# Splitting a wait on the key matrix, moving two score-buffer fills and a wait on the queries in a gated cross-attention and mixture-of-experts kernel

## The chip, the cores and the metric

The kernel runs on one core of one Trainium2 chip. The metric is the device time of one execution in microseconds. The kernel before ran three times: 523.16 us is the median, 522.91 and 524.99 us are the lowest and the highest. A further execution was profiled; all rows in this text come from that one.

## The reference

Two sequences of 1,024 tokens with 256 features each attend to a context of 77 rows, and pass through a mixture of eight experts. The biases and the reshapes into 16 heads of 16 features are left out here:

```
qn = layernorm(x)
q, k, v = qn @ Wq.T + bq, ctx @ Wk.T + bk, ctx @ Wv.T + bv
scores = where(mask, q @ k.T / 4, -10000)          # per head: 1024 x 77
x = x + tanh(g_xattn) * (softmax(scores) @ v @ Wo.T + bo)
xn2 = layernorm(x)
top_v, top_i = top_k(xn2 @ gate_w.T, 2); probs = softmax(top_v)
x = x + tanh(g_ffn) * sum over the 2 experts of prob * (silu(xn2 @ wg.T) * (xn2 @ wu.T)) @ wd.T
```

## The kernel before, in words

The 2,048 tokens are 16 tiles of 128 (`NT`), four tiles to a group (`GT`, `NG` = 4). There are three stages. The prologue normalises the tiles, turns them on TensorE, and projects queries (`project_q`), keys (`project_k`) and values (`project_v`). The attention stage takes one tile per step. The expert stage gathers each expert's tokens from HBM and runs them through its three matrices; it takes well over half of the time.

Every engine has an instruction stream of its own, written out by hand, and the streams meet at semaphores. A wait at the head of a stream holds back all that stands behind it on that engine, so the order around the change is the order of the statements.

Keys: `project_k` (L862) writes both sequences' keys. VectorE copies them with the bias (`take_k`, L1193) and counts `dve_c` up to `DVE_KT`. Then the block matrix `kbd` is built, which spreads the keys by head: VectorE multiplies the two halves of sequence 0 (L1201), GpSimd the two halves of sequence 1 (L475). All four multiplications count the one semaphore `kbd_done`. TensorE waits for all four (L1020) before the scores of tile 0, though tiles 0 to 7 belong to sequence 0 and read VectorE's half alone.

Score buffers: a tile's 16 x 77 scores go into `s_sb`, which GpSimd first fills with -10000 (`fill`, L480). VectorE then copies in the scores that the mask lets through (`masked`, L1239), and takes the row maxima (`maxima`, L1256). GpSimd subtracts these (`subtract`, L486), ScalarE takes the exponential (`exps`, L661), TensorE turns the result in ten pieces into banks 3, 4 and 5 (`probs_t`, L903), ScalarE copies it back (`probs`, L644), and TensorE multiplies by the values (`values`, L975).

Prologue order on TensorE, after the keys: `attend(0)` with tile 0's scores, pieces of `project_q` and `project_v`, `attend(1)`, and the rest of the queries up to `project_q(3, 1)`. Then come several waits, among them one for all of the queries (`q_done`, L1032), and `attend(2)`, whose first work is `probs_t(0)`. The queries' products lie in banks 5 and 6; VectorE's `take_q` (L1186) empties them. ScalarE copies tile 2's queries with `place_q(2, 0)` (L632), which waits for all queries too.

Prologue order on GpSimd: constants, the reciprocal square roots (L467, L469), the two `kbd` products, `fill(0, 0)` and `fill(1, 1)` (L527, L528), a wait for VectorE's `gbo` (`DVE_GBO`, L531), the bias additions `add_bias` (L536) with `subtract` of tiles 0 and 1 between them, three writes that prepare `xrow`, and the attention steps.

Of the kernel before, what the change touches and what calls it, by code (L numbers as in the profile page):

```python
# [12 lines left out]
ALU = mybir.AluOpType  # L13
# [3 lines left out]
P = 128  # L17
B, S, D = 2, 1024, 256
NH, DK, NK = 16, 16, 77
KP = 80  # L20
NE, FI = 8, 1024
KC = D // P
HC = NH // KC
# [3 lines left out]
NG = NT // GT  # L27
# [5 lines left out]
NEG_FILL = -10000.0  # L33
# [26 lines left out]
def has(t, back):  # L60

    return not isinstance(t, int) or 0 <= t - back < NT

def moe_block(nc, x, ctx_t, mask, g_x, g_f, w_qkv_t, w_o_t, b_cols, bo, gate_t, wg_t, wu_t, wd_t, out):
# [3 lines left out]
    with ExitStack() as ctx:  # L69
# [3 lines left out]
        def old(name, shape, dt=F32):  # L73
            return early.enter_context(nc.sbuf_tensor(name, shape, dt))

        def sem(name):
            return ctx.enter_context(nc.semaphore(name))
# [31 lines left out]
        s_sb = [old(f"s_sb{n}", [P, NH, KP]) for n in range(2)]  # L109
# [14 lines left out]
        blk = old("blk", [P, HC])  # L124
# [93 lines left out]
        dve_c = sem("dve_c")  # L218
        act_c = sem("act_c")
        k_done = sem("k_done")  # L220
        kbd_done = sem("kbd_done")
        v_done = sem("v_done")
        v_taken = sem("v_taken")

# [7 lines left out]
        q_done = sem("q_done")  # L232
# [3 lines left out]
        fill_done = sem("fill_done")  # L236
# [172 lines left out]
        def _(pool):  # L409
            n_c = [0]  # L410

            def step(ins):
                n_c[0] += 1
                ins.then_inc(pool_c, 1)
# [54 lines left out]
                pool.tensor_tensor(shift[:, tiles], minus[:, tiles], rstd[:, tiles], ALU.mult).then_inc(shift_done, GT)  # L469

            pool.wait_ge(dve_c, DVE_KT)
            for c in range(KC):
                k0 = (KC + c) * HC * KP
                pool.tensor_tensor(kbd[:, k0:k0 + HC * KP].rearrange("p (h k) -> p h k", h=HC),  # L475
                                   kt[:, c, KP:2 * KP].unsqueeze(1).to_broadcast([P, HC, KP]),
                                   blk[:, :].unsqueeze(2).to_broadcast([P, HC, KP]), ALU.mult).then_inc(kbd_done, 1)

            def fill(t, u):  # L480
                if has(t, 2):
                    pool.wait_ge(sub_done, t - 1)
                    pool.sem_inc(pool_go, 1)
                pool.memset(s_sb[u][:, :, 0:NK], NEG_FILL).then_inc(fill_done, 1)
# [39 lines left out]
                if has(t, 4):  # L524
                    scale(t - 4, u)

            fill(0, 0)  # L527
            fill(1, 1)  # L528

            pool.wait_ge(dve_c, DVE_GBO)  # L531

# [11 lines left out]

            pool.wait_ge(q_ps, KC * NG)
            pool.wait_ge(v_done, B)
            pool.wait_ge(kbd_done, B * KC)
            step(pool.memset(xrow[:, :, :, TOK_COL + 1:ROW], 0.0))
            for k in range(2):
                step(pool.iota(xrow[:, k, :, TOK_COL:TOK_COL + 1].bitcast(I32), [[S, B], [1, TPB], [0, 1]],  # L550
# [43 lines left out]
            with pool.Fori(SP_PADS, NE) as e:  # L594
                n = pool.value_load(cnt_i[0:1, bass.ds(e, 1)], min_val=0, max_val=NTOK)
# [252 lines left out]
        def _(pe):  # L848
# [38 lines left out]
            def project_q(g, c, b=None, chunks=((), ())):  # L887
                pe.wait_ge(xnt_done, GT * g + GT)
                if g > 0:
                    pe.wait_ge(q_done, 2 * g - (1 - c))  # L890
                for k in range(KC):
                    mm = pe.matmul(ps[5 + c][:, :], lhsT=w_qkv[:, 0, k, c * P:(c + 1) * P],
                                   rhs=xnt[:, k, g * GT * P:(g + 1) * GT * P], start=(k == 0), stop=(k == KC - 1))
                    if k == KC - 1:
                        mm.then_inc(q_ps, 1)
                    for j in chunks[k]:
                        project_v(b, j)
                if g < NG - 1:
                    for t in range(2):
                        xn_t((g + 1) * GT + 2 * c + t, t)  # L900

            def probs_t(t, u):  # L903
                pe.wait_ge(exp_done, t + 1)
                for n, (bank, chunks) in enumerate(((3, (0, 1, 2, 3)), (4, (4, 5, 6, 7)), (5, (8, 9)))):
                    if n == 2 and has(t, 2):
                        pe.wait_ge(x2_done, t - 1)
                    if has(t, 1):
                        pe.wait_ge(pt_done, 3 * t)
                    for i, j in enumerate(chunks):  # L910
                        mm = pe.transpose(ps[bank][:, i * P:(i + 1) * P], p_sb[u][:, j * P:(j + 1) * P], ident[:, :])  # L911
                    mm.then_inc(pt_ps, 1)
# [71 lines left out]
            def attend(t, g, r, b_scores, b_values):  # L984
                u = r % 2
                if has(t, 2):
                    probs_t(t - 2, u)
                if has(t, 0) and has(t, 1):
                    pe.wait_ge(s_copied, t)
                if r == 2 and has(t, 2 * GT):  # L990
                    ranks(g - 2, ps[2])
                if has(t, 5):
                    if r == 1 and has(t, 2 * GT):
                        pe.wait_ge(lg_copied, g - 1)
                    logits(t - 5, 1 - u, (r - 5) % GT)
                if has(t, 0):
                    scores(t, u, b_scores, g - 1 if r == 2 and has(t, 2 * GT) else None)
                if has(t, 4):
                    route_t(t - 4, u)
                if has(t, 3):  # L1000
                    out_t(t - 3, 1 - u)
                if has(t, 2):
                    if has(t, 3):
                        pe.wait_ge(on_done, t - 2)
                    values(t - 2, u, b_values)
                if has(t, 3):
                    project_o(t - 3, 1 - u)
# [9 lines left out]
            pe.wait_ge(dve_c, DVE_CTX)  # L1017
            project_k()
            project_q(1, 0, 0, ((0,), (1,)))
            pe.wait_ge(kbd_done, B * KC)  # L1020
            attend(0, 0, 0, 0, 0)
            project_q(1, 1, 0, ((2,), (3, 4)))
            attend(1, 0, 1, 0, 0)
# [5 lines left out]
            pe.wait_ge(v_taken, B * HCH)  # L1029
            pe.wait_ge(pool_c, POOL_CONSTS)  # L1030
            pe.wait_ge(in_rest, IN_REST)
            pe.wait_ge(q_done, KC * NG)  # L1032
            for t in range(2, 2 * GT):
                attend(t, t // GT, t % GT, 0, 0)
            with pe.Fori(2, NG) as g:
# [3 lines left out]
            for t in (NT - 2, NT - 1):  # L1039
                probs_t(t, t % 2)  # L1040
                if t == NT - 2:
                    logits(t - 3, 1, GT - 1)
                else:
                    pe.wait_ge(xn2t_done, t - 2)
                out_t(t - 1, 1 - t % 2)
                pe.wait_ge(on_done, t)
                values(t, t % 2, 1)
                project_o(t - 1, 1 - t % 2)
                if t == NT - 2:
                    route_t(t - 2, t % 2)  # L1050
                    pe.wait_ge(s_copied, NT)
                    ranks(NG - 2, ps[2], True)
# [94 lines left out]
        def _(dve):  # L1147
# [45 lines left out]
            def take_k():  # L1193
                dve.wait_ge(k_done, 1)
                for c in range(KC):
                    step(dve.tensor_scalar(kt[:, c, :], ps[0][:, c * B * KP:(c + 1) * B * KP], bc[:, 1, c:c + 1],
                                           None, ALU.add))
                assert n_c[0] == DVE_KT
                settle()
                for c in range(KC):  # L1200
                    dve.tensor_tensor(kbd[:, c * HC * KP:(c + 1) * HC * KP].rearrange("p (h k) -> p h k", h=HC),  # L1201
                                      kt[:, c, 0:KP].unsqueeze(1).to_broadcast([P, HC, KP]),
                                      blk[:, :].unsqueeze(2).to_broadcast([P, HC, KP]), ALU.mult).then_inc(kbd_done, 1)

            def take_v(b):
# [18 lines left out]
            for r in range(0, 192, KP):  # L1225
                n = min(NK, 192 - r)
# [4 lines left out]
            moments(3)  # L1231
            take_q(0)
            take_k()
            dve.wait_ge(in_rest, IN_REST)
            dve.wait_ge(act_c, 1)
# [371 lines left out]
```

## Time and profile before

| what | us |
|---|---|
| median of three runs | 523.16 |
| lowest, highest | 522.91, 524.99 |
| the profiled execution, its time | 522.45 |
| its span, first to last instruction | 520.8 |

TensorE is busy for 468.9 us of the span, VectorE for 335.6, ScalarE for 264.8 and GpSimd for 205.2. The prologue runs to about 47 us, the attention to about 182 us, the experts to the end. In rows of a timeline a line has the start in us, the duration in us, the engine, the line of the kernel, the operation, what is written and read, and the count; a bracket at its end is the idle time of the engine just before and what ended it. A line that merges several instructions spans from the first's start to the last's end. PEld is TensorE's loading of weights, which runs beside its products.

### The profile page before, as it was taken

The numbers are of one execution on the slowest core, as the hardware profiler recorded it, in microseconds if no ns is written. First come the engines' busy times: TensorE is split into PE (matmuls) and PEld (weight loads), VectorE is DVE, ScalarE is ACT, GpSimd is POOL, SyncE is SP. The second block draws the span as 40 slices with busy tenths as digits, with TensorE's granted clock in tenths as the row PEclk, the third lists the DMA queues.
The fourth block names the chain that finished last, engine by engine and source line by source line (L and its number), as shares of the span: only waits on it lengthen the run. The fifth ranks groups of instructions, "written<-read, shape, count | busy, mean of one in ns | idle before, by whom it ended". The sixth has DMA issues, their size and how long they took to land.

```text
span 520.8 us, 11137 instructions
## 1 busy us (share of the span) xinstructions
PE 468.9 (90%) x3340; PEld 431.5 (83%) x3341; DVE 335.6 (64%) x856; ACT 264.8 (51%) x586; POOL 205.2 (39%) x207
## 2 busy tenths in 40 slices
PE   0998989999999488999999999999999999999970
PEld 0565777787888388989999999999999999999960
DVE  4785776785877477458468468469468469454450
ACT  2544576565665464455356456456456356443430
POOL 6396545558777563123033033033133132132033
PEclk9999999999999689999999999999999999999995
DMA  8940000008111525956435435435535531331221
GB/s 276 340 138 1 1 0 2 2 11 321 75 42 53 138 103 138 331 69 178 111 45 172 115 45 169 112 44 169 116 44 169 118 41 12 37 36 20 32 24 16
DMA packets 64129, 50.34 MB, mean 97 GB/s; under 512 B 50304, under 2 KB 58368, under 8 KB 60768
## 3 DMA queue, kind: packets, MB, share of 16 engines
q1 hardware_dynamic: 53872, 22.91, 17.7%
q0 software_dynamic: 7488, 10.35, 10.5%
q10 hardware_dynamic: 2736, 16.68, 9.3%
q8 instruction: 16, 0.26, 0.2%
q14 instruction: 17, 0.14, 0.1%
HBM read 33.82 MB, written 16.62 MB: 97 GB/s over the span
## 4 chain that ended last, share of the span: by engine, by line
PE 47%; DVE 3%; DMA 3%; issue 3%; SPq 3%; POOL 1%; ACT 1%; DVEq 0%; POOLq 0%; ACTq 0%
PE ps L1078 31%; PE ps L1088 14%; PE ps L1101 2%; SPq L361 2%; DVE w_lo L1505 1%; DMA xs_t<-xs 1%; POOL xs L504 1%; DMA xs<-pad_rows 1%; POOL out L589 1%; DMA xs<-big,slot 1%; DVE ht L1484 1%; DMA meta_t<-xs 1%; DVE y L1498 1%; ACT sg L766 0%; ACT xt L757 0%
## 5 line engine op out<-in xcount | busy, mean ns | idle before, releaser
L1078 PE MATMUL ps<-xt,w_hi 128*128 128x282 f32 x1024 | 196.7, 296 | 6.0 <-ACT xt L757 2.2
L589 POOL DMA_INDIRECT out<-y,idx x48 | 74.4, 1551 | 228.5 <-DVE y L1498 220.7
L1078 PEld LDWEIGHTS ps<-xt,w_hi 128*128 128x128 f32 x1024 | 155.2, 191 | 8.6 <-ACT xt L757 3.2
L1088 PE MATMUL ps<-ht,w_hi 128*128 128x282 f32 x512 | 118.9, 293 | 0.8 <-DVE ht L1484 0.8
L1078 PE MATMUL ps<-xt,w_lo 128*128 128x282 f32 x512 | 108.7, 294 | 0.0
L1479 DVE TENSOR_TENSOR hid<-sg,ps 128x282 f32<-128x282 f32 x128 | 57.3, 447 | 65.5 <-ACT sg L766 64.0
L766 ACT ACTIVATE sg<-ps 128x282 f32<-128x282 f32 x128 | 52.0, 407 | 87.3 <-PE ps L1078 85.5
L1088 PEld LDWEIGHTS ps<-ht,w_hi 128*128 128x128 f32 x512 | 88.3, 189 | 1.5 <-DVE ht L1484 1.5
L1484 DVE TENSOR_TENSOR ht<-hid,ht 128x282 fp32r<-128x282 f32 x128 | 57.7, 451 | 38.5 <-ACT ht L770 36.4
L1078 PEld LDWEIGHTS ps<-xt,w_lo 128*128 128x128 f32 x512 | 82.4, 190 | 0.0
L770 ACT CAST ht<-hid 128x282 fp32r<-128x282 f32 x128 | 54.9, 429 | 45.2 <-DVE hid L1479 45.1
L1088 PE MATMUL ps<-ht,w_lo 128*128 128x282 f32 x256 | 75.2, 294 | 0.0
L490 POOL TENSOR_TENSOR p_sb<-s_sb,mx 128x1280 f32<-128x1280 f32 x16 | 37.3, 2330 | 37.1 <-DVE mx L1260 28.5
L1505 DVE TENSOR_TENSOR w_lo<-w_raw,w_hi 128x1024 fp32r<-128x1024 f32 x42 | 51.2, 1218 | 0.0
L1088 PEld LDWEIGHTS ps<-ht,w_lo 128*128 128x128 f32 x256 | 48.1, 188 | 0.0
L777 ACT CAST w_hi<-w_raw 128x1024 fp32r<-128x1024 f32 x42 | 43.7, 1041 | 0.0
L504 POOL DMA_INDIRECT xs<-big,slot x32 | 33.6, 1052 | 18.4 <-DVE slot L1353 10.7
L980 PE MATMUL ps<-vb,pt 128*128 128x136 f32 (+1 forms) x320 | 39.9, 280 | 1.1 <-ACT pt L649 1.1
L980 PEld LDWEIGHTS ps<-vb,pt 128*128 128x128 f32 x320 | 38.2, 190 | 1.5 <-issue 1.5
L1245 DVE COPY_PREDICATED s_sb<-mask_now,ps 128x462 f32<-128x462 uint8 x32 | 20.4, 694 | 24.7 <-PE ps L951 24.6
L649 ACT COPY pt<-ps 128x512 f32<-128x512 f32 (+1 forms) x48 | 22.3, 520 | 19.6 <-PE ps L911 19.5
L944 PE MATMUL ps<-kbd,q_now 128*128 128x480 f32 x64 | 29.4, 582 | 1.3 <-POOL kbd L475 1.3
(163 smaller groups left out, 580.7 us busy)
## 6 DMA issues: line engine op xcount, KB each, us to landing
w_raw<-in_wg_t ACTq DMA_DIRECT2D x5, 1024.0 KB, 4.8
w_raw<-in_wu_t ACTq DMA_DIRECT2D x5, 1024.0 KB, 4.8
w_raw<-in_wd_t ACTq DMA_DIRECT2D x5, 1024.0 KB
xs_t<-xs SPq DMA_DIRECT2D x136, 36.0 KB, 2.2
xs<-pad_rows SPq DMA_DIRECT2D x12, 297.0 KB, 8.7
w_raw<-in_wg_t SPq DMA_DIRECT2D x3, 1024.0 KB, 7.4
w_raw<-in_wu_t SPq DMA_DIRECT2D x3, 1024.0 KB, 10.9
w_raw<-in_wd_t SPq DMA_DIRECT2D x3, 1024.0 KB
```

Source lines behind the costliest of these rows:

```text
L490: pool.tensor_tensor(p_sb[u][:, :].rearrange("p (h k) -> p h k", h=NH), s_sb[u][:, :, :], mx[u][:, :].unsqueeze(2).to_broadcast([P, NH, KP ...
L504: pool.indirect_dma_start(xs, bass.IndirectOffsetOnAxis(ap=slot[:, k, t:t + 1], axis=0), xrow[:, k, t, :], None)\
L589: pool.indirect_dma_start(out_rows, bass.IndirectOffsetOnAxis(ap=idx[0:TC, c:c + 1], axis=0), y[0:TC, c, :], None, bounds_check=NTOK - 1, ...
L766: act.activation(sg[:, i % 2, :], ps[2 * (i % 2)][:, 0:TR], ACT.Silu).then_inc(silu_done, 1)
L770: act.copy(ht[:, 0, i, :], hid[:, i % 2, :]).then_inc(ht_hi, 1)
L777: act.copy(w_hi[1 - u][:, k, cols], w_raw[:, k, cols]).then_inc(split_hi, 1)
L980: mm = pe.matmul(ps[6][:, c * HC * VW:(c + 1) * HC * VW], lhsT=pt[u][:, c * HCH + j, :], rhs=vb_flat[:, bass.ds(v0, HC * VW)], start=(j == ...
L1078: mm = pe.matmul(ps[2 * (i % 2) + m][:, 0:TR], lhsT=w[:, m, k * FI + i * P:k * FI + (i + 1) * P], rhs=xt[:, part, k, :], start=(k == 0 and ...
L1088: mm = pe.matmul(ps[4 + c][:, 0:TR], lhsT=w[:, 2, j * D + c * P:j * D + (c + 1) * P], rhs=ht[:, part, j, :], start=(j == 0 and part == 0 a ...
L1479: dve.tensor_tensor(hid[:, i % 2, :], sg[:, i % 2, :], ps[2 * (i % 2) + 1][:, 0:TR], ALU.mult)\
L1484: dve.tensor_tensor(ht[:, 1, i, :], hid[:, i % 2, :], ht[:, 0, i, :].bitcast(F32), ALU.subtract)\
L1505: dve.tensor_tensor(w_lo[1 - u][:, k, cols], w_raw[:, k, cols], w_hi[1 - u][:, k, cols].bitcast(F32), ALU.subtract).then_inc(split_lo, 1)
```

## The change

`kbd_done` becomes two semaphores: `kbd0_done` for VectorE's two products, `kbd1_done` for GpSimd's two. Tile 0's scores wait for `kbd0_done` alone; `kbd1_done` is waited for ahead of `attend(2)`. GpSimd fills both score buffers ahead of its wait for the keys, not after its products. The wait for all queries leaves the place ahead of `attend(2)`, and stands in `probs_t(0)` ahead of its third bank (bank 5, pieces 8 and 9).

```diff
             # GpSimd
+            for u in range(2):
+                pool.memset(s_sb[u][:, :, 0:NK], NEG_FILL).then_inc(fill_done, 1)
             pool.wait_ge(dve_c, DVE_KT)
             for c in range(KC):
...
-                                   blk[:, :].unsqueeze(2).to_broadcast([P, HC, KP]), ALU.mult).then_inc(kbd_done, 1)
+                                   blk[:, :].unsqueeze(2).to_broadcast([P, HC, KP]), ALU.mult).then_inc(kbd1_done, 1)
...
-            fill(0, 0)
-            fill(1, 1)
...
-            pool.wait_ge(kbd_done, B * KC)
+            pool.wait_ge(kbd0_done, KC)
+            pool.wait_ge(kbd1_done, KC)
             step(pool.memset(xrow[:, :, :, TOK_COL + 1:ROW], 0.0))
             # TensorE, probs_t
                     if n == 2 and has(t, 2):
                         pe.wait_ge(x2_done, t - 1)
+                    if isinstance(t, int) and t == 0 and n == 2:
+                        pe.wait_ge(q_done, KC * NG)
             # TensorE, prologue
             project_q(1, 0, 0, ((0,), (1,)))
-            pe.wait_ge(kbd_done, B * KC)
+            pe.wait_ge(kbd0_done, KC)
             attend(0, 0, 0, 0, 0)
...
             pe.wait_ge(in_rest, IN_REST)
-            pe.wait_ge(q_done, KC * NG)
+            pe.wait_ge(kbd1_done, KC)
             for t in range(2, 2 * GT):
                 attend(t, t // GT, t % GT, 0, 0)
             # VectorE, take_k
-                                      blk[:, :].unsqueeze(2).to_broadcast([P, HC, KP]), ALU.mult).then_inc(kbd_done, 1)
+                                      blk[:, :].unsqueeze(2).to_broadcast([P, HC, KP]), ALU.mult)\
+                        .then_inc(kbd0_done, 1)
```

## Rows read from the trace of the kernel before

**Rows 1.** The page, second part: TensorE's granted clock in 40 slices, in tenths.

```profile
PEclk9999999999999689999999999999999999999995
```

**Rows 2.** The page, fourth part: the chain that ended last, shares by line.

```profile
PE ps L1078 31%; PE ps L1088 14%; PE ps L1101 2%; SPq L361 2%; DVE w_lo L1505 1%; DMA xs_t<-xs 1%; POOL xs L504 1%; DMA xs<-pad_rows 1%; POOL out L589 1%; DMA xs<-big,slot 1%; DVE ht L1484 1%; DMA meta_t<-xs 1%; DVE y L1498 1%; ACT sg L766 0%; ACT xt L757 0%
```

**Rows 3.** Timeline, 22 to 29 us: the key matrix and tile 0's scores.

```profile
22.61 0.68 DVE L1196 TENSOR_SCALAR big<-ps,bc 128x160 f32<-128x160 f32 x2 [0.77 <-PE ps L865]
...
23.33 0.83 DVE L1201 TENSOR_TENSOR kbd<-big,blk 128x640 f32<-128x640 f32 x1
...
23.37 3.69 POOL L475 TENSOR_TENSOR kbd<-big,blk 128x640 f32<-128x640 f32 x2 [3.90 <-DVE big L1196]
...
24.07 1.88 DVE L1201 TENSOR_TENSOR kbd<-big,blk 128x640 f32<-128x640 f32 x1
...
25.18 0.60 PE L851 MATMUL ps<-ident,xn 128*128 128x128 f32 x4
...
25.87 1.34 DVE L1236 TENSOR_SCALAR gbo<-gbo,tg 128x256 f32<-128x256 f32 x1
...
27.01 2.36 POOL L484 MEMSET s_sb<- 128x1232 f32 x2
...
27.11 1.88 PE L944 MATMUL ps<-kbd,q_now 128*128 128x480 f32 x4 [1.34 <-POOL kbd L475]
```

**Rows 4.** Timeline, 29 to 37 us: what follows on GpSimd and VectorE.

```profile
29.33 4.16 POOL L536 TENSOR_TENSOR x_all<-x_all,gbo 128x256 f32 x6
...
31.45 1.49 DVE L1260 TENSOR_REDUCE mx<-s_sb 128x16 f32<-128x1280 f32 x1
...
33.44 2.34 POOL L490 TENSOR_TENSOR p_sb<-s_sb,mx 128x1280 f32<-128x1280 f32 x1
...
34.88 1.63 DVE L1218 COPY vb<-bm 128x40 f32<-128x40 f32 x2
```

**Rows 5.** Timeline, 41 to 51 us: the last queries and the first attention step.

```profile
41.42 0.65 ACT L620 COPY big<-ps 128x256 f32<-128x256 f32 x2 [1.81 <-PE ps L851]
...
42.12 3.70 PE L892 MATMUL ps<-big 128*128 128x512 f32 x8 [0.52 <-ACT big L620]
...
45.86 0.75 DVE L1189 TENSOR_SCALAR qt<-ps,bc 128x512 f32<-128x512 f32 x1 [0.97 <-PE ps L892]
...
46.64 0.41 ACT L637 COPY q_now<-qt 128x256 f32<-128x256 f32 x1 [4.58 <-DVE qt L1189]
...
46.86 1.28 PE L911 MATMUL ps<-ident,p_sb 128*128 128x128 f32 x10 [1.04 <-POOL big L550]
...
47.98 1.78 PE L944 MATMUL ps<-kbd,q_now 128*128 128x480 f32 x4
48.06 1.34 ACT L649 COPY pt<-ps 128x512 f32<-128x512 f32 x3
...
50.13 2.48 PE L980 MATMUL ps<-vb,pt 128*128 128x136 f32 x20
...
50.49 1.27 DVE L1245 COPY_PREDICATED s_sb<-mask_now,ps 128x462 f32<-128x462 uint8 x2 [3.88 <-PE ps L951]
```

**Rows 6.** Waits, 50 to 170 us: waiter, releaser, us in total, times, longest.

```profile
POOL p_sb L490 <- DVE mx L1260: 27.3, 10, 6.0
DVE s_sb L1245 <- PE ps L951: 22.1, 12, 3.9
...
PEld ps L911 <- DVE x_all L1266: 6.9, 10, 1.2
```

**Rows 7.** Timeline and chain that ended last, 185 to 227 us: start, us, what.

```profile
185.10 0.96 POOL L504 DMA_INDIRECT xs<-big,slot  x1 [6.29 <-DVE slot L1353]
...
221.26 5.32 DMA xs_t<-xs
```

**Rows 8.** Busy time in stretches, core 0: engines' busy us (count), then PEclk, DMA share, GB/s.

```profile
176.00:182.00 6.00, 2.02 (x16) 1.44 (x16) 3.36 (x17) 1.43 (x4) 2.19 (x3) 0.50 0.67 173
182.00:186.50 4.50, 4.47 (x20) 4.50 (x21) 2.56 (x14) 2.91 (x6) 1.10 (x2) 0.54 0.36 146
186.50:200.00 13.50, 11.76 (x91) 11.53 (x90) 12.48 (x31) 8.96 (x17) 8.61 (x7) 1.00 0.25 84
```

More of the change, by code:

```diff
@@ L220, in moe_block @@
         k_done = sem("k_done")
-        kbd_done = sem("kbd_done")
+        kbd0_done = sem("kbd0_done")
+        kbd1_done = sem("kbd1_done")
         v_done = sem("v_done")
```

## The prediction

> **What bounds the kernel now.** I read the page's clock line first, then the chain that ended last, then the timeline around the three edits, then the waits of the attention stage. None of the edits touches an expert instruction. They can pay only by bringing forward the moment at which everything behind the prologue begins. So two questions decide: how much earlier does the prologue's chain run, and does the rest move with it?
>
> In the prologue TensorE is the one that is kept waiting. It ended its last transposes at 25.18 + 0.60 = 25.78 us, sat idle for 1.34 us and began tile 0's scores at 27.11, released by GpSimd's half of the key matrix [rows 3]. That half ends at 23.37 + 3.69 = 27.06, so from a semaphore to TensorE it takes 0.05 us. VectorE's half, which alone is read by tile 0, ended at 24.07 + 1.88 = 25.95 [rows 3]. At the end of the prologue TensorE stops once more, for 1.04 us, before tile 0's first transposes at 46.86 [rows 5]. The profile names a GpSimd instruction as releaser, but TensorE waits there for none that is late. VectorE's last copy of queries ends at 45.86 + 0.75 = 46.61, which fits the wait for all queries [rows 5].
>
> **The change, part by part.**
>
> *Scores wait for VectorE's keys alone.* TensorE can begin at 25.95 + 0.05 = 26.00, where it began at 27.11. That is 1.11 us. The bounds: at most 1.33, since it is busy until 25.78; at the least 0, if VectorE's half comes as late as GpSimd's. I take 1.11, as both ends come straight from rows.
>
> Does that reach 42 us? From 27.11 on TensorE's queries, values, transposes and tile 1's scores follow one another. Its only other stop is 0.52 us at 42.12, on ScalarE's copies, and ScalarE had itself waited 1.81 us for TensorE before these [rows 5]. A string of work that waits for itself moves as a whole: the last query product now ends at 42.12 + 3.70 = 45.82, then at 44.71.
>
> *Fills ahead of the keys.* GpSimd sits idle for 3.90 us before its key products, which start at 23.37 [rows 3]. So it is free at 19.47, and the two fills, 2.36 us together, end at 21.83. That leaves 1.54 us before the keys come: the fills cost nothing and delay nothing. If that cover went, each microsecond of overrun would push the key products and the bias additions, but not tile 0's scores. They issue no DMA, and pass two products and the wait for `gbo`, which ends at 25.87 + 1.34 = 27.21 [rows 3]. The bias additions, 4.16 us for six, begin near 27.26 where they began at 29.33, and end near 31.4 [rows 4]. The subtraction of tile 0 then waits for VectorE's maxima instead: these end at 31.45 + 1.49 = 32.94, now 31.83, so it starts near 31.9 and not at 33.44 [rows 4], 1.55 us earlier. One follow-up is friendly: VectorE's two small copies at 34.88 take 1.63 us while GpSimd subtracts [rows 4], and get out sooner. None of this is on TensorE's string, whose next dates with VectorE move by the same 1.11. I put 0 on this part by itself. Its bounds are 0 and 0.2: without it, tile 0's exponential would hold ScalarE's next copy up by a little, as it could start no sooner than 33.44 + 2.34 = 35.78.
>
> *The wait for the queries, moved into the third bank.* Eight of ten transposes need only banks 3 and 4. After the first edit TensorE is free at 44.71. The ten turns take 47.98 - 46.86 = 1.12 us to the scores behind them [rows 5], so from 44.76 they would be over at 45.88; the last copy of queries ends at 46.61 - 1.11 = 45.50 and hardly holds the third bank up. Behind them stand tile 2's scores, which need ScalarE's copy of that tile's queries. That copy still waits for all queries, and ends at 46.64 + 0.41 - 1.11 = 45.94. So the scores begin at 45.99 where they began at 47.98: 1.99 us earlier, 0.88 of it from this edit. What is late next is ScalarE, whose copies of the turned tile ended at 48.06 + 1.34 = 49.40 and follow its query copy and a weight cast; they move by 1.11 only, to 48.29. The products with the values began at 50.13, behind the scores [rows 5]. Behind the scores they could now start at 45.99 + 2.15 = 48.14, behind ScalarE's copies at 48.34. The later one counts: 1.79 us in all, 0.68 from this edit. VectorE's masked copies at 50.49 follow the scores and move by 1.99, to 48.50. The bounds of this edit are 0, if ScalarE sets the pace, and 1.04, the whole stop. I take 0.68, the smaller of what TensorE and VectorE gain, as later steps wait for both.
>
> *The new waits.* TensorE's wait for GpSimd's keys ahead of `attend(2)` asks for what was done at 27.06, near 44.7: nothing. GpSimd's two waits in place of one, ahead of the writes to `xrow`, are as old: nothing. VectorE's wait for the fills asks for 21.83: nothing.
>
> **The sum.** 1.11 + 0 + 0.68 = 1.79 us, say 1.8. Attention carries it on: GpSimd waits there for VectorE, VectorE for TensorE, TensorE for VectorE [rows 6], in a ring, and no wait in that list is for a DMA. The first send of rows for the last group of tiles, at 185.10, is released by VectorE's slots [rows 7], so it moves too, and the expert stage with it. The profiled execution took 522.45, so it becomes 520.65. It lies 0.71 below the median of the runs, and on the median's level the forecast is 523.16 - 1.8 = 521.4 us, which is 0.34% faster. About 0.5%, 2.6 us, is what a measurement of this kernel can tell from no change, so my likeliest case counts as the same.
>
> **The rivals.**
>
> *The order at the shared port.* VectorE's first key product took 0.83 us and its second 1.88, while GpSimd's two together took 3.69 [rows 3]. This looks like taking turns: V to 24.15, G, V to 25.95, G to 27.06, and `gbo` only then. A turn of GpSimd is then (3.69 - 0.78 - 0.80) / 2 = 1.05 us. VectorE starts first, by 0.04 us. If GpSimd came first, VectorE's second product would end at 23.33 + 2 x 1.05 + 2 x 0.83 = 27.09, the first term would be gone, and 0.7 would be left: 522.5 us. For it speaks the small margin; against it, that GpSimd waits idle for the same semaphore as before. I give it 0.06. The Trainium skill, "SBUF — State Buffer", section "Who interferes with whom", says of VectorE and GpSimd that issue order decides who blocks, and that the loser blocks for the whole instruction; the 1.88 us agree with that.
>
> *ScalarE sets the pace.* If attention's ring is led by the engine that gains least, the last edit brings nothing: 1.11 us, 522.05. For it, that ScalarE's first steps all hang on the last queries; against it, that ScalarE waits for others in the ring and is waited for in few places. I give it 0.10.
>
> *The tail takes it back.* In the tail the chain runs through transfers, one of which took 5.32 us [rows 7]. If such a transfer meets other traffic at another moment, 1 to 2 us can go, and the sum is about nil: 523.1 us. Against it, that all issues there move together. 0.08.
>
> *A longer low clock, the case on the slower side.* From 176 to 182 us TensorE is busy for a third of the time and its granted clock is 0.50, the lower level of 1.2 GHz; it is 0.54 until 186.5 and full after that [rows 8]. In the low stretch 21 weight loads went through in 4.5 us, or 4.67 per us, and in the next 13.5 us 90, or 6.67 [rows 8]. If the earlier start shifted the work against the clock so that it rose at 202 and not at 186.5, 103 loads would need 22.1 us and not 15.5. Of these 6.6 us about 2.0 vanish in TensorE's idle time [rows 8]; with the gain taken off, 2.8 are left: 526.0 us. It decides from about 201 us on; a rise before that stays within the bound or is hidden. Nothing in the trace says that the rise would not follow the work as it does now, so 0.04.
>
> **How the numbers follow.** The forecast has 0.72, the rivals 0.06, 0.10, 0.08 and 0.04. The terms at their upper ends give 1.33 + 1.04 = 2.37, or 520.8; a low run, as the lowest is 0.25 below the median, makes it 520.5. The port, ScalarE and the tail lie between 522 and 523.2, so the range goes from 520.4 to 523.3 and leaves out the clock and odd scatter. No case is faster by over 2.6 us, but the three runs spread over 2.1 us and the forecast lies 0.8 from that edge: 0.10 faster. Slower is the clock case: 0.04. The same: 0.86.
>
> **What would show it.** Right: tile 0's scores near 26.0, with the idle time before them down to about 0.2; fills between 19.5 and 21.9; the subtraction of tile 0 near 31.9; tile 0's first transposes near 44.8 and tile 2's scores near 46.0; the products with the values near 48.3; the first send of the last group near 183.3. Wrong: key products of VectorE that end near 27.1, ScalarE copies that gain less than 1.1, a tail whose first expert products start as late as before, or a clock that stays low beyond 190 us.

## The result and the profile after

The first measurement gave 519.95 us (median of 8 runs, 519.12 to 520.57) against 523.03 us for the kernel before (median of 8, 522.28 to 525.47): a ratio of 0.9941 with a 95% interval of 0.9922 to 0.9960. That is 3.1 us, where 1.8 were forecast, and the median lies 0.45 us below the range. The profiled execution took 519.92 us, its span is 518.3 us.

The first fence is the timeline of the changed kernel; its lines answer to [rows 3 to 5]. Line numbers have moved by up to 4, and the fills stand at a line of their own, L474.

```profile
19.16 2.21 POOL L474 MEMSET s_sb<- 128x1232 f32 x2
...
22.35 0.68 DVE L1199 TENSOR_SCALAR big<-ps,bc 128x160 f32<-128x160 f32 x2 [0.78 <-PE ps L866]
...
23.06 2.62 DVE L1204 TENSOR_TENSOR kbd<-big,blk 128x640 f32<-128x640 f32 x2
23.11 3.69 POOL L478 TENSOR_TENSOR kbd<-big,blk 128x640 f32<-128x640 f32 x2 [1.73 <-DVE big L1199]
...
25.74 1.88 PE L947 MATMUL ps<-kbd,q_now 128*128 128x480 f32 x4 [0.23 <-DVE kbd L1204]
...
27.31 4.16 POOL L536 TENSOR_TENSOR x_all<-x_all,gbo 128x256 f32 x6 [0.51 <-ACT xn L616]
...
31.63 2.33 POOL L493 TENSOR_TENSOR p_sb<-s_sb,mx 128x1280 f32<-128x1280 f32 x1 [0.16 <-DVE mx L1264]
...
44.28 1.45 PE L914 MATMUL ps<-ident,p_sb 128*128 128x128 f32 x10
44.48 0.75 DVE L1192 TENSOR_SCALAR qt<-ps,bc 128x512 f32<-128x512 f32 x1 [0.96 <-PE ps L893]
...
45.27 0.41 ACT L638 COPY q_now<-qt 128x256 f32<-128x256 f32 x1 [4.58 <-DVE qt L1192]
...
45.82 1.85 PE L947 MATMUL ps<-kbd,q_now 128*128 128x480 f32 x4
46.68 1.33 ACT L650 COPY pt<-ps 128x512 f32<-128x512 f32 x3
...
48.07 2.12 PE L983 MATMUL ps<-vb,pt 128*128 128x136 f32 x16
```

TensorE's stop before tile 0's scores shrank from 1.34 us [rows 3] to 0.23, released by VectorE. Its stop before tile 0's transposes, 1.04 us [rows 5], is gone: the transposes begin while the queries' last copy is still to come. The fills lie in GpSimd's idle time, which is 1.73 us after them and was 3.90 without them [rows 3].

Counted from the start of VectorE's copy of the keys, which stands ahead of every wait that was edited (22.61 us in [rows 3], 22.35 here), so that what came before it drops out, tile 0's scores moved from 4.50 to 3.39 us behind it, which is 1.11, and the first products with the values from 27.52 to 25.72, which is 1.80. The forecast had 1.11 and 1.79. So the steps were there, and the question is where the other 1.3 us came from.

The next two fences are TensorE in the timeline at the end of attention, the kernel before first and the changed one below it.

```profile
171.89 0.61 PE L971 MATMUL ps<-gate_sb,xn2t 128*128 128x8 f32 x4 [0.46 <-ACT xn2t L669]
173.71 0.69 PE L851 MATMUL ps<-ident,xn 128*128 128x128 f32 x2 [1.21 <-ACT xn L677]
174.86 1.02 PE L971 MATMUL ps<-gate_sb,xn2t 128*128 128x8 f32 x4 [0.46 <-ACT xn2t L669]
```

```profile
169.93 0.61 PE L974 MATMUL ps<-gate_sb,xn2t 128*128 128x8 f32 x4 [0.46 <-ACT xn2t L670]
171.75 0.44 PE L852 MATMUL ps<-ident,xn 128*128 128x128 f32 x2 [1.21 <-ACT xn L678]
172.65 1.02 PE L974 MATMUL ps<-gate_sb,xn2t 128*128 128x8 f32 x4 [0.46 <-ACT xn2t L670]
```

The same two transposes take 0.69 us in the one and 0.44 in the other, and the products behind them begin 1.15 us after them and 0.90 us. The two stretches below are granted clocks, of the kernel before first; the third number from the end of a line is the clock.

```profile
170.00:176.00 6.00, 3.76 (x17) 2.82 (x18) 1.65 (x8) 2.88 (x6) 5.03 (x8) 0.70 0.36 104
```

```profile
168.00:174.00 6.00, 3.72 (x18) 2.90 (x18) 1.69 (x8) 2.88 (x7) 4.84 (x8) 0.85 0.31 85
```

The stretches are laid so that they hold nearly the same work. In stretches of half a microsecond the clock leaves 1.00 in both traces between 172.0 and 172.5 us from the span's start, but the work is 1.96 us further on, so one more step is done at the full clock. In the sections below that is 0.28 us on top of the steps for this pair.

### The profile page after: what moved, and what is told of

It reads as the page before. It is cut to its first block, busy times and chain, and to the rows that moved or that the text cites. A ratio compares the mean times of both kernels' runs of the same rounds, so it can differ in the third digit from the quotient of the medians.

```text
span 518.3 us, 11138 instructions
## 1 busy us (share of the span) xinstructions
PE 469.8 (91%) x3340; PEld 432.2 (83%) x3341; DVE 334.8 (65%) x856; ACT 264.6 (51%) x586; POOL 205.2 (40%) x207
## 4 chain that ended last, share of the span: by engine, by line
PE 48%; DVE 3%; DMA 3%; issue 3%; SPq 2%; POOL 1%; ACT 1%; DVEq 0%; POOLq 0%; ACTq 0%
PE ps L1081 31%; PE ps L1091 14%; PE ps L1104 2%; SPq L362 2%; DVE w_lo L1509 1%; DMA xs<-pad_rows 1%; DMA xs_t<-xs 1%; POOL xs L507 1%; POOL out L590 1%; DMA xs<-big,slot 1%; DVE ht L1488 1%; DMA meta_t<-xs 1%; DVE y L1502 1%; ACT sg L767 0%; ACT xt L758 0%
```

## The experiments

Each kernel was timed beside runs of the kernel before on the same chip. The ratio is to those runs, with its 95% interval. The time shown for "before" is the median of that job. The ratio is an estimate of its own, not the quotient of the two medians, and lies up to 0.15% from that.

**One edit at a time.** The keys' wait alone:

```diff
-            pe.wait_ge(kbd_done, B * KC)
+            pe.wait_ge(kbd0_done, KC)
             attend(0, 0, 0, 0, 0)
...
             pe.wait_ge(in_rest, IN_REST)
+            pe.wait_ge(kbd1_done, KC)
```

> Of the three edits only the split of the key wait; fills and the wait for the queries stand as before. Theory A (each edit moves the start of attention by its own step, and the end follows one for one; the rest of the 3.1 us is no edit's): attention begins 1.1 us earlier and the time falls by 1.1 us, to a ratio of 0.998. Theory B (the shift is worth more than its length in the tail, as transfers or the clock there keep their own time): attention 1.1 us earlier, but the time falls by 1.5 us or more. Theory C (the fills carry the rest): 1.1 us at both places.

Measured: 520.52 us, before 521.98, ratio 0.9976 (0.9960 to 0.9992). From the keys' copy to the first products with the values 26.40 us, 1.12 less than before.

The fills alone:

```diff
+            for u in range(2):
+                pool.memset(s_sb[u][:, :, 0:NK], NEG_FILL).then_inc(fill_done, 1)
             pool.wait_ge(dve_c, DVE_KT)
...
-            fill(0, 0)
-            fill(1, 1)
```

> Of the three edits only the fills ahead of GpSimd's keys. Theory A and B: attention begins within 0.2 us of before and the time is the same within 0.3 us. Theory C: the time falls by about 1.3 us, with some of it visible as an earlier start of tile 0's work on VectorE or GpSimd.

Measured: 521.97 us, before 521.98, ratio 0.9997 (0.9982 to 1.0012); 27.51 us to the values, as before.

The queries' wait alone:

```diff
+                    if isinstance(t, int) and t == 0 and n == 2:
+                        pe.wait_ge(q_done, KC * NG)
...
-            pe.wait_ge(q_done, KC * NG)
```

> Of the three edits only the move of the wait for the queries into the third bank. Theory A: tile 2's scores begin 0.9 us earlier, the products with the values 0.7 us, and the time falls by 0.7 us, ratio 0.9987. Theory B: 0.7 us at the start of attention, 1.0 us or more at the end. Theory C: as A.

Measured: 521.43 us, ratio 0.9991 (0.9977 to 1.0004); 26.82 us to the values, 0.70 less.

Keys and queries together, the fills left where they were:

> The split of the key wait and the move of the queries' wait, with the fills where they were. Theory A: attention begins 1.8 us earlier, the time falls by 1.8 us, ratio 0.9966. Theory B: 1.8 us at the start of attention, about 3 us at the end, ratio 0.994. Theory C: about 1.8 us at both places, and so 1.3 us short of the whole change.

Measured: 520.46 us, ratio 0.9956 (0.9936 to 0.9976); 25.71 us to the values, 1.81 less. In the trace each edit brings what it was forecast to bring, and they add: 1.12, 0.01, 0.70, and 1.81 for two. In time the single edits agree with their steps within the intervals, which reach 0.7 to 0.8 us to either side. The fills alone bring nothing, against theory C; the ratio of the two edits lies between what A and B had forecast and settles neither. The traces had more to tell. The keys' copy itself came anywhere from 22.28 to 23.63 us in these four, ahead of every wait that was edited, and the stretch from the last group's first send to the second expert tile's results took from 49.85 to 53.15 us.

**The whole change again, a delay, and the tail's loads.** The changed kernel unedited:

> The changed kernel once more, beside more runs of before. Theory A (the edits are worth 1.7 us, and the rest of the first measurement's 3.1 us is scatter: of the prologue's loads, and of the loads of the third expert tile's rows in the tail): a ratio near 0.9966, a time 1.7 to 1.9 us below before. Theory B (the change also makes the tail regularly shorter): a ratio near 0.994 again, and from the first send of the last group to the second expert tile's results less than 50.4 us, where the kernel before took 50.8.

Measured: 519.00 us, before 522.11, ratio 0.9941 (0.9924 to 0.9959). The tail's stretch, from the last group's first send to the second expert tile's results, was 50.04 us in its trace. Ratio and stretch are what theory B had named, but 50.04 lies within what the kernels with one edit showed, 49.85 to 50.36, so the stretch is no sign of a tail that the change shortens.

The changed kernel with four products that nobody reads:

```diff
             pe.wait_ge(kbd1_done, KC)
+            for _ in range(4):
+                pe.matmul(ps[7][:, 0:D], lhsT=ident[:, :], rhs=w_o[:, 0, :], start=True, stop=True)
             for t in range(2, 2 * GT):
```

> The changed kernel with four more products on TensorE, into an idle part of bank 7, between the queries and the first attention step: they take about 1.8 us of TensorE and are read by nobody. Theory A: attention begins 1.4 to 1.8 us later than in the changed kernel, the time goes up by as much, and little is left of the gain, ratio 0.999. Theory B, if the extra comes with the position in time: ratio 0.999 too, having lost 3 us for 1.6; if it comes with something else in the code: ratio about 0.997.

Measured: 521.53 us, ratio 0.9980 (0.9966 to 0.9994). The values begin 1.19 us later than in the changed kernel (26.91 us from the keys' copy), so 0.6 us of the step is left, and 0.6 us is what the median is below before. The delay itself was mis-sized, at 1.2 us for 1.4 to 1.8: the four products took 1.89 us, of which 0.7 did not reach the values. Theories A and B had forecast the same ratio here, so this run does not tell them apart.

The later load of expert 2's weights, in the changed kernel and in the one before:

```diff
-            for k in range(3):
-                sp.wait_ge(split_lo, 6 + 2 * k + 2)
-                load_weight(2, k)
             sp.wait_ge(pads_sent[0], SP_PADS * 16)
...
             with sp.Fori(2, n0 + 1) as i:
                 load_rows(i * TR + (i // n0) * (REGION - n0 * TR), i)
+            for k in range(3):
+                sp.wait_ge(split_lo, 6 + 2 * k + 2)
+                load_weight(2, k)
```

> The changed kernel, with the loads of expert 2's three weight matrices issued behind the loads of the third expert tile's rows, not ahead of them. Theory A: these rows no longer queue with 3 MB of weights, TensorE does not stop for them, and the stretch from the first send of the last group to the second tile's results is 50 us or less; the time falls by 0.5 to 2 us more, to a ratio near 0.994. Theory B: the tail is already short in the changed kernel, so nothing more than 0.3 us.

> The kernel before with the same later issue of expert 2's weights and none of the three edits. Theory A: the time falls by 0.5 to 2 us as well, and the distance to the changed kernel with this edit is 1.7 us. Theory B: it gains the 1.3 us that the change won in the tail, and the distance shrinks to or below 1.7 us, while that of the two kernels without the edit stays near 3.

Measured: 518.70 us, ratio 0.9938 (0.9919 to 0.9958), and 520.97 us, ratio 0.9978 (0.9963 to 0.9994), before 522.11. The tail's stretch was 48.83 and 48.69 us. In the traces the wait for the third tile's rows is thus a cost of its own, which both kernels have: the stretch lost 1.2 us in the changed kernel and, against the first trace, 2.1 in the one before. The times of this job show it for the kernel before, by 1.14 us; the changed kernel fell only from 519.00 to 518.70, as theory B had it. The two kernels' distance went from 3.1 to 2.3 us, where A had forecast 1.7 with the edit and B 1.7 or less.

**Are the fills worth something beside the other two?** The whole change was still lower than its steps, and the two edits without the fills were not.

> The changed kernel a third time, for the 1.3 us that the two first measurements of it have more than the sum of its steps. Theory A (those 1.3 us come from the tail, where a few runs of before wait longer for the third tile's rows, and not from a further step): 1.8 to 3.1 us below before, attention 1.7 us earlier after the keys, any more only behind 195 us. Theory D (the fills are worth 1.3 us when they stand beside the two other edits): 3 us below before again and 1.3 us below the keys and queries alone, in the same job.

> The two moved waits without the fills, beside the whole change on one chip. Theory A: within 0.5 us of the whole change, both near 2 us below before. Theory D: 1.8 us below before, 1.3 us above the whole change.

> The two moved waits without the fills, and expert 2's weights issued behind the third tile's rows. Theory A: with the tail's wait out of the way it is as fast as the whole change with the same edit was, 3.3 us below before. Theory D: 1.3 us slower than that, 2.0 us below before.

> The kernel before against itself: a ratio of 1.000 within 0.0015 by every theory. Its profile gives a second sample of the kernel before: the keys' time may lie anywhere from 22.3 to 23.7 us with the moment at which TensorE's products get faster, and the stretch from the last group's first send to the second tile's results anywhere from 49.8 to 53 us.

Measured, with before at 522.31: the whole change 519.65, ratio 0.9949 (0.9935 to 0.9964); the two edits 519.92, ratio 0.9956 (0.9940 to 0.9971); the two edits with the later weights 518.87, ratio 0.9939 (0.9924 to 0.9955); the kernel before against itself 522.10, ratio 0.9998 (0.9986 to 1.0009). With the tail's wait out of the way the fills made no difference, 518.87 to 518.70 in two jobs on one chip. In this job the later weights took 1.05 us off the two edits. Without them it stayed open, so two copies of each ran side by side, on another chip:

> The changed kernel again, in a job with the kernel that lacks the fills. Theory A (the fills are worth nothing beside the two other edits, and the whole change's further 1.1 us is the scatter of the tail): the mean of both copies lies within 0.4 us of the mean of both copies without the fills, some 2 us below before. Theory D (beside the two others the fills are worth 1 us): 2.9 us below before and 1 us below the kernel without them.

> The two moved waits without the fills. Theory A: within 0.4 us of the whole change. Theory D: 1 us above it, 1.9 us below before.

> Second copy of the whole change in this job, for the number of runs. Theory A and D as for the first copy; its profile gives one more sample of the tail: from the last group's first send to the second tile's results 50.0 to 50.5 us as in three samples so far, or 52.5 us and more as in both samples without the fills.

> Second copy without the fills in this job. Theory A: the stretch from the last group's first send to the second tile's results near 50.3 us, as chance alone made the two samples before long. Theory D, if it acts there: 52.5 us or more again.

Measured, with before at 522.20: the whole change 520.12 and 520.22, ratios 0.9969 (0.9954 to 0.9985) and 0.9966 (0.9951 to 0.9981); the two edits 520.16 twice, ratios 0.9958 (0.9944 to 0.9972) and 0.9957 (0.9941 to 0.9973). Theory D falls: beside the other two the fills are worth nothing that can be measured. By the medians both kernels are 2.0 us below before here; by the ratios the whole change is 1.7 and the two edits are 2.2. The tail's stretch was 50.36 and 50.12 us without the fills, and 51.35 and 50.14 with them. So the two long ones (53.15 and 52.50) were not the lack of the fills; the delayed kernel, which has the fills, showed 52.70.

**The tail once more**, on yet another chip:

> The changed kernel with expert 2's weights issued behind the third tile's rows, once more. If the tail's wait for these rows is a cost of its own, next to the change: 3.0 us below before (1.8 for the change, 1.2 for the tail), ratio 0.994, and the stretch from the last group's first send to the second tile's results near 48.8 us. If its first measurement was low by scatter: 2.0 us below before, ratio 0.996.

> The kernel before with the same later issue, once more, beside it. Cost of its own: 1.2 us below before, and the changed kernel 1.8 us below this one. Scatter: the same as before within 0.3 us.

Measured: 518.33 us, ratio 0.9934 (0.9922 to 0.9946), and 520.33 us, ratio 0.9973 (0.9962 to 0.9984), before 521.83. This is the steadiest pair, with runs from 517.99 to 519.18 and from 519.86 to 521.00. Their distance, 2.00 us, is what the three edits are worth. Together with the later weights the change is 3.5 us faster than the kernel before, the best version that was run.

The table has the sections of the span in the traces, in us. A is the time of the keys' copy, B from there to the first products with the values, C to the fifth tile's output product, D to the last group's first send, E to the second tile's results, F to the end of the span. All numbers are starts in the timelines.

| kernel | A | B | C | D | E | F |
|---|---|---|---|---|---|---|
| before | 22.61 | 27.52 | 42.23 | 92.74 | 50.79 | 284.91 |
| before, copy | 22.47 | 27.52 | 42.23 | 92.34 | 50.27 | 284.57 |
| change | 22.35 | 25.72 | 42.35 | 92.46 | 50.30 | 285.12 |
| change, fourth | 23.85 | 25.72 | 42.34 | 92.50 | 51.35 | 284.84 |
| keys and queries, first | 22.28 | 25.71 | 42.35 | 92.69 | 53.15 | 284.72 |
| before, later weights, second | 23.06 | 27.52 | 42.25 | 92.74 | 48.93 | 284.80 |
| change, later weights, second | 22.58 | 25.72 | 42.35 | 92.48 | 48.68 | 284.89 |

B answers to the edits alone: 27.52 or 25.72, whatever the run. C is 0.1 us longer with them, and it is so with the queries' wait alone too (42.35). A differs by up to 1.5 us between copies of one kernel, and E by up to 3.0. The first pair's spans differ by 2.5 us: 1.80 in B and 0.28 in D, which go with the change, and 0.26 in A and 0.49 in E, which do not; C and F take 0.33 back.

D goes with the place of the clock's fall in the work. Read from stretches of half a microsecond, the fall comes between 171.8 and 175.5 us over the twenty traces. In the fourteen where it comes at most 11.0 us ahead of the last group's first send, D is 92.34 to 92.54; in the six where it comes earlier, by 11.2 to 12.7 us, D is 92.69 to 92.74. Eleven of the twelve traces with both waits moved and no delay are of the first kind, and four of the five of the kernel before and of the fills alone, the later weights included, are of the second.

The tail is not shorter for the change: with the weights where they were, E has a mean of 50.9 us over the nine traces with both waits moved and no delay, and of 50.3 over the two of the kernel before and the three with one edit.

What moves A most stands in the timelines of two executions: TensorE's products of queries ahead of the keys, and the keys' copy. First the two edits without the fills, first measurement; below it the changed kernel, fourth.

```profile
18.83 1.88 PE L894 MATMUL ps<-big 128*128 128x512 f32 x4
...
22.28 0.68 DVE L1200 TENSOR_SCALAR big<-ps,bc 128x160 f32<-128x160 f32 x2 [0.78 <-PE ps L867]
```

```profile
19.55 2.73 PE L893 MATMUL ps<-big 128*128 128x512 f32 x4
...
23.85 0.68 DVE L1199 TENSOR_SCALAR big<-ps,bc 128x160 f32<-128x160 f32 x2 [0.78 <-PE ps L866]
```

The same four products take 1.88 us in one execution and 2.73 in the other. In the changed kernel's own trace the four before those took 3.75 us, at 14.83, twice as long. So TensorE's products change speed between 18 and 22 us, and the moment differs by execution. In the first pair, before and change, it hardly differed: of the 0.26 us in A there, 0.23 are TensorE's first transposes, which begin at 11.44 and 11.21 us.

What moves E is in the chain that ended last, in the tail. First the two edits without the fills, whose E is 53.15; then the changed kernel, with 50.30; then the changed kernel with the later weights, second measurement, with 48.68.

```profile
216.57 2.92 SPq L362
...
220.19 5.41 DMA xs_t<-xs
...
226.49 2.25 PE ps L1082 x8
228.74 1.32 PE ps L1092 x6
```

```profile
216.69 1.50 SPq L362
...
218.87 4.96 DMA xs_t<-xs
...
224.72 1.30 PE ps L1081 x8
```

```profile
199.89 3.24 DMA xs_t<-xs
...
204.02 1.30 PE ps L1081 x8
205.33 1.05 PE ps L1091 x6
206.38 3.10 PE ps L1081 x24
```

In the first two the chain waits for the third tile's rows: one issue of a load held the SP queue for 2.92 or 1.50 us, and the rows then took 5 us to land. In the third the chain is TensorE's from 204 us on. In the first, TensorE's products of 1.30 us took 2.25. This is the granted clock of that execution there:

```profile
224.00:225.00 1.00, 0.00 (x0) 0.00 (x0) 0.48 (x1) 0.38 (x2) 0.00 (x0) 1.00 0.88 95
...
226.00:227.00 1.00, 0.51 (x2) 0.51 (x3) 1.00 (x4) 0.60 (x2) 0.00 (x0) 0.71 0.00 0
227.00:228.00 1.00, 1.00 (x6) 1.00 (x5) 0.82 (x4) 0.26 (x1) 0.00 (x0) 0.50 0.00 0
```

TensorE had no work from 224 to 225 us, in two stops of 1.41 and 0.60 us around four products; its clock then went to 0.50, the level of 1.2 GHz. So here the wait cost itself and what the low clock took after it. The three traces whose E is above 52 us are the three of the twenty whose clock went to 0.50 between 221 and 232 us.

## Why the prediction was right or wrong

*The keys' wait:* as forecast, 1.11 us; tile 0's scores begin 3.38 or 3.39 us behind the keys' copy in every trace with this edit. *The fills:* 0, as forecast; they lie in idle time, and the subtraction of tile 0 moved from 33.44 [rows 4] to 31.63 without anybody gaining. *The queries' wait:* 0.68 us forecast, 0.70 measured alone and with the keys. The transposes began earlier than I had thought, at 44.28, where the last query products end at 44.44 in the timeline, but ScalarE's copy of tile 2's queries still sets the scores, as forecast.

*"The rest moves with it":* nearly. On the way through attention 0.10 us were lost (section C), and some 0.26 us came on top where the clock falls (section D). Both are small, and I had neither. I had also read [rows 1] one slice too late: the two slices with the low clock are 169 to 195 us, not 182 to 208, so the fall lies in the last steps of attention. The clock was in the prediction only as a danger; here the shift against it paid. The copy of the kernel before, whose clock fell later, has a short D too, so this term depends on the execution. With it the traces of the steadiest pair give 1.80 - 0.10 + 0.26 = 1.96 us, and its medians are 2.00 apart.

*The level and the range* are the step that failed: "the forecast is 523.16 - 1.8 = 521.4 us", with a low end that took the distance of 0.25 us between the lowest of three runs and their median for the scatter, and left out that the sections D and E can add to a gain. In five later jobs the kernel before had medians of 521.83 to 522.31, so 523.16 was a high draw, while the changed kernel's five medians went from 519.00 to 520.22. The five ratios, 0.9941, 0.9941, 0.9949, 0.9969 and 0.9966, have a mean of 0.9953, or 2.4 us. The first measurement's 3.1 us is at the large end of that, beside a kernel before that stood at 523.03 in that job. The trace of before had one sample each of the two sections that scatter. I read the 5.32 us of a transfer in the chain [rows 7] as something that could only take from the gain; a section that varies by 3 us from one execution to the next moves the result both ways. The chance of 0.10 for more than 0.5% was too small for the same reason.

*Rivals.* The order at the shared port did not flip: GpSimd's product started 0.05 us behind VectorE's in the changed kernel, at 23.11 and 23.06, and both took what they had taken before, 3.69 and 2.62 us; the order, 0.04 or 0.05 us apart, and the two times are the same in all twenty traces. The Trainium skill, "SBUF — State Buffer", section "Who interferes with whom", has the first to issue block the other; the unchanged times agree with it, but no run here turned the order round, so what that would cost was not tried. ScalarE did not set the pace: two edits gave 1.81 us to the values, and the last is worth 0.70 by itself, of which 0.58 are left at the fifth tile's output product. The tail did not take the gain back, as E shows. The clock did not stay low: it reads 1.00 again from 186.5 us in the trace before and from 186.0 in the changed one.

What stays open is the 0.4 us between the 2.0 us of the traces and the mean of the five ratios; each of these has an interval of 0.8 to 1.0 us to either side, so it may be scatter. The four ratios without the fills have a mean of 0.9957, or 2.3 us.

## What to carry to other kernels

Count a change in the prologue from a mark that it cannot move, and compare sections: here one section repeated the two steps to 0.02 us in every trace while the totals scattered by three. Before a range is put on a total, ask which sections wait for a transfer or run while TensorE's clock changes, and take their scatter from several executions, not from one. A wait that TensorE has for data is worth looking for even where it is not what is being edited: loading the next weights behind the rows that are needed first took 1.1 and 1.5 us off the median of the kernel before, in two jobs, and 0.3 off the changed kernel in the one job that timed it both ways.

## What the runs showed of the hardware

TensorE's products got faster between 18 and 22 us after the start, at a moment that differs by execution. With the start of its first transposes, which lies between 11.21 and 11.55 us, that moved the keys' copy between 22.18 and 23.85 us over twenty traces. The granted clock in the profile reads 1.00 in these stretches, so it does not show this; the durations do (3.75, 2.73 and 1.88 us for four products of one size). In a row of 36 KB loads issued behind 3 MB of weights on the same queue one issue took 2.92 us, where most take under 0.5, and the rows came 5.4 us after the last. Behind the weights these rows were in the chain that ended last in thirteen of fifteen traces; issued ahead of them, in none of five.
